# Two transformer layers: seven block products for eight in the upward projections of both MLPs

## What was changed

The weights of fc1, gate and up are laid out by pairs of feature blocks. For the pairs 2 to 7 of each (the first two pairs stay as they were), the 2x2x2 block product (two feature blocks, two halves of the contraction, two batch elements) is done by seven products of 256 columns, in Winograd's form of Strassen's method, in place of eight. GpSimd makes four sums of the weight blocks of each piece and four sums of the tokens; ScalarE and VectorE split these too; TensorE accumulates the products in two banks, P and R, with copies on ScalarE and sums on VectorE between; and halves of the downward products are put between them. New tiles take the places of old ones; the second MLP's tokens are first written to an fp32 tile.

```diff
+    def make_sums(self, pool, n):                     # class WeightStream
...
+        a11, a12, a22, a21 = [raw[:, i * QUARTER:(i + 1) * QUARTER] for i in range(4)]
+        s1, s2, s3, s4 = [out[:, i * QUARTER:(i + 1) * QUARTER] for i in range(4)]
+        pool.wait_ge(*self.arrival(n))
+        pool.wait_ge(*self.sum_freed[e])
+        pool.tensor_tensor(s3, a11, a21, ALU.subtract).then_inc(self.sum_step, 1)
+        pool.tensor_tensor(s1, a21, a22, ALU.add).then_inc(self.sum_step, 1)
+        pool.wait_ge(self.sum_step, 4 * e + 1)
+        pool.tensor_tensor(s2, a22, s3, ALU.subtract).then_inc(self.sum_step, 1)
+        pool.wait_ge(self.sum_step, 4 * e + 3)
+        pool.tensor_tensor(s4, a12, s2, ALU.subtract).then_inc(self.sum_step, 1)
...
# GpSimd
+                stream.make_sums(pool, fast0[0])
                 for t in range(TB, TT):
                     reciprocal_root(MLP0, t)
+                token_sums(m0, MLP0)
+                stream.make_sums(pool, fast0[1])
                 bias_residual(1, 0, b2)
...
# ScalarE, first MLP
+                stream.split_high(act, fast0[0])
+                stream.split_sums_high(act, fast0[0])
                 modulate(MLP0, 1, 0)
                 modulate(MLP0, 1, 1)
...
+                for q in range(FAST0, NJ // 2):
+                    keep_first(0, m0, q, FAST0, L)
+                    if q == FAST0:
+                        gelu(2)
+                        gelu(3)
+                    keep_middle(0, m0, q, FAST0, L)
+                    keep_seventh(0, m0, q, FAST0, L)
+                    stream.split_high(act, fc2_pieces[q - 1])
+                    if q + 1 < NJ // 2:
+                        stream.split_high(act, fc1_pieces[q + 1])
+                        stream.split_sums_high(act, fc1_pieces[q + 1])
+                    else:
+                        stream.split_high(act, fc2_pieces[q])
+                    gelu_pair(q)
+                    if q == ANGLES_AT + 1:
                         sines_of_angles()
...
# TensorE: one step, a pair of feature blocks (two keys in the second MLP)
+                def fast_step(n, m, q, first, stage, keys, down_key, downs, between):
...
+                    ps = next_bank(pe, "P", n, q)
...
+                        done = quarter_products(ps[:, columns(x)], stream.quarter(key, q, 0), feature_pair(0, 0), x == 0, x == width - 1)
...
+                    rs = next_bank(pe, "R", n, q)
...
+                        done = quarter_products(rs[:, columns(x)], stream.quarter(key, q, 1), feature_pair(1, 0), x == 0, x == width - 1)
...
+                    for j, part in downs[:between[0]]:
+                        half_down(m, down_key, j, part)
+                    pe.wait_ge(m.snapped, 3 * i + 1)
+                    pe.wait_ge(m.t_low, 3)
...
+                        done = quarter_products(ps[:, columns(x)], stream.sums(key, q, 2), token_sum(T2), False, x == width - 1)
...
+                    pe.wait_ge(m.summed, 3 * i + 1)
...
+                        done = quarter_products(rs[:, columns(x)], stream.sums(key, q, 3), token_sum(T3), x == 0, x == width - 1)
...
+                    for j, part in downs[between[0]:between[1]]:
+                        half_down(m, down_key, j, part)
+                    pe.wait_ge(m.snapped, 3 * i + 2)
+                    pe.wait_ge(m.t_low, 4)
...
+                        done = quarter_products(ps[:, columns(x)], stream.sums(key, q, 1), token_sum(T1), False, x == width - 1)
...
+                    pe.wait_ge(m.snapped, 3 * i + 3)
...
+                        done = quarter_products(rs[:, columns(x)], stream.quarter(key, q, 2), token_sum(T4), False, x == width - 1)
...
+                    for j, part in downs[between[1]:between[2]]:
+                        half_down(m, down_key, j, part)
+                    pe.wait_ge(m.summed, 3 * i + 2)
...
+                        done = quarter_products(ps[:, columns(x)], stream.sums(key, q, 4), feature_pair(1, 1), False, x == width - 1)
...
+                    for j, part in downs[between[2]:]:
+                        half_down(m, down_key, j, part)
...
# VectorE, first MLP
+                for q in range(FAST0, NJ // 2):
+                    block_odd_first(0, m0, q, FAST0, L, blocks0[:, 2, :])
+                    if q == FAST0:
+                        low_u(m0, 2)
+                        low_u(m0, 3)
+                    stream.split_low(dve, fc2_pieces[q - 1])
+                    if q + 1 < NJ // 2:
+                        stream.split_low(dve, fc1_pieces[q + 1])
+                        stream.split_sums_low(dve, fc1_pieces[q + 1])
+                    else:
+                        stream.split_low(dve, fc2_pieces[q])
+                    block_even_second(0, m0, q, FAST0, L, blocks0[:, 1, :])
+                    block_even_first(0, m0, q, FAST0, L, blocks0[:, 0, :])
+                    if q == ANGLES_AT:
                         angles()
+                    if q == ANGLES_AT + 2:
                         cosines()
+                    low_pair(m0, q)
...
# VectorE, second MLP
+                for q in range(FAST1, NJ // 2):
+                    block_odd_first(1, m1, q, FAST1, C, blocks1[:, 2, :, :].rearrange("p x l -> p (x l)"))
+                    if q + 1 < NJ // 2:
+                        stream.split_low(dve, gate_pieces[q + 1])
+                        stream.split_sums_low(dve, gate_pieces[q + 1])
+                        stream.split_low(dve, up_pieces[q + 1])
+                        stream.split_sums_low(dve, up_pieces[q + 1])
+                    block_even_second(1, m1, q, FAST1, C, blocks1[:, 1, :, :].rearrange("p x l -> p (x l)"))
+                    stream.split_low(dve, down_pieces[q])
+                    block_even_first(1, m1, q, FAST1, C, blocks1[:, 0, :, :].rearrange("p x l -> p (x l)"))
+                    gated_pair(q)
+                    low_pair(m1, q)
```

More of the change, by code:

```diff
@@ L41 @@
 SLOTS = 8
-ANGLES_AT = 7
-LAG0, LAG1 = 5, 3
+ANGLES_AT = 3
+FAST0, FAST1 = 2, 2
+LAG0, LAG1 = 4, 2
+SUMS = 4
+QUARTER = 2 * P
 LN_EPS = 1e-6
@@ L86, with hidden_column @@
           + mlp_pieces(["gate", "up"], "down"))
+SUMMED = [n for n, (key, at, _) in enumerate(STREAM) if key in ("fc1", "gate", "up") and at // PIECE >= (FAST0 if key == "fc1" else FAST1)]
+def hidden_column(j, k):
+    return j // 2 * PIECE + (k if j % 2 else CC + (k + 2) % CC) * P
 class WeightStream:
@@ L146, in parts, with quarter, wait_for_sums, sums @@
         return [tile[n % RING][:, at:at + width] for tile in (self.high, self.low)]
[L149 to L153, removed]
+    def quarter(self, key, q, i):
+        return self.parts(key, q * PIECE + i * QUARTER, QUARTER)
+    def wait_for_sums(self, pe, key, q):
+        pe.wait_ge(self.sum_low_ready, SUMMED.index(self.piece(key, q * PIECE)) + 1)
+    def sums(self, key, q, i):
+        e = SUMMED.index(self.piece(key, q * PIECE))
+        return [tile[e % SUMS][:, (i - 1) * QUARTER:i * QUARTER] for tile in (self.sum_high, self.sum_low)]
+def split_products(pe, out, stat, mov, first, last, shared=False):
+    pe.matmul(out, stat[0], mov[0], start=first, stop=False, skip_group_check=shared)
+    pe.matmul(out, stat[0], mov[1], start=False, stop=False, skip_group_check=shared)
+    return pe.matmul(out, stat[1], mov[0], start=False, stop=last, skip_group_check=shared)
 def wait(eng, sem, value):
@@ L184 @@
 USES += [("out1", 2), ("h", MLP1, 0, 0), ("h", MLP1, 0, 1), ("out1", 3), ("h", MLP1, 1, 0), ("h", MLP1, 1, 1)]
-USES += [(kind, j) for j in range(HALVES1, NJ) for kind in ("gate", "up")]
+USES += [(kind, j) for j in range(HALVES1, 2 * FAST1) for kind in ("gate", "up")]
+USES += [(bank, 1, q) for q in range(FAST1, NJ // 2) for bank in "PR"]
 assert len(set(USES)) == len(USES)
@@ L298, in __init__, with h32_count, h32_of @@
                 self.tile_ready = [sem(f"m{n}_tile{t}") for t in range(TT)]
+                self.products, self.snapped, self.summed = [sem(f"m{n}_{k}") for k in ("products", "snapped", "summed")]
+                self.t_sum, self.t_high, self.t_low = [sem(f"m{n}_{k}") for k in ("t_sum", "t_high", "t_low")]
+        first_product, middle_sum, seventh = rows[:, 0, :], rows[:, 1, :], mask[:, :, :].rearrange("p t l -> p (t l)")
         chunks = [(uh[:, i, :], ul[:, i, :]) for i in range(4)]
         m0, m1 = Mlp(0, LAG0, chunks + [(uh_more[:, i, :], ul_more[:, i, :]) for i in range(2)]), Mlp(1, LAG1, chunks)
+        def h32_count(stage, b):
+            return NB * WIDE_STAGES.index(stage) + b + 1
+        def h32_of(stage, b):
+            return h32_second if b and stage != ATTENTION0 else h32_first
         TAKEN = {("rows", i): (rows_taken, i + 1) for i in range(len(SECTIONS))}
@@ L316, in two_layers, with hidden_freed @@
         TAKEN |= {("kv", b): (kv_taken, b + 1) for b in range(NB)} | {("r", b, i): (a1.t_taken, 3 * b + i + 1) for b in range(NB) for i in range(3)}
-        TAKEN |= {("u", j): (m0.act_ready, j + 1) for j in range(NJ)}
```

(59 more changed lines are left out.)

270 lines of the change are left out of this document (221 added, 49 removed).

## The program it belongs to

```python
# layer 0: B=16, L=256, C=512, 16 heads, hidden size 4*C = 2048
x = x + attn(_ln(x) * (scale1 + 1.0) + shift1) * gamma1
h = _gelu_tanh((_ln(x) * (scale2 + 1.0) + shift2) @ Wfc1.T + bfc1)
x = x + (h @ Wfc2.T + bfc2) * gamma2
# layer 1: 8 query heads, 1 key/value head, rotary positions
h = ada_rms(x, time_emb, ln1_w, ln1_tw)
...
x = res + ctx @ Wo.T
h = ada_rms(x, time_emb, ln2_w, ln2_tw)
mlp = jax.nn.silu(h @ Wg.T) * (h @ Wu.T) @ Wd.T
return x + mlp
```

## The kernel as it stood

| what | value |
|---|---|
| time, median of 3 runs | 453.68 us |
| span of the profiled execution (slowest core, 6) | 452.8 us |
| that execution, all cores | 443.9 to 452.8 us |
| PE (TensorE matmul) busy | 421.4 us, 93% |
| DVE (VectorE) busy | 258.5 us, 57% |
| ACT (ScalarE) busy | 196.7 us, 43% |
| POOL (GpSimd) busy | 97.4 us, 22% |
| PE's share of the chain that ended last | 73% |
| PE busy, 160 to 240 us (first MLP) | 80.00 of 80 us, granted clock 1.00 |
| PE busy, 340 to 440 us (second MLP) | 100.00 of 100 us, granted clock 1.00 |
| POOL busy, 160 to 230 and 340 to 440 us | 0.00 us |

### One profiled run, no edit

The page is one execution under the profiler, slowest core; times in us unless marked ns, Lnnn a source line. Parts: engine busy times, 40 slices in busy tenths (PEclk is TensorE's granted clock), DMA queues, the critical chain, the costliest instruction groups (busy, mean ns, idle before and its releaser), DMA issues.

```text
span 452.8 us, 6491 instructions; the slowest of 8 cores (443.9 to 452.8 us)
## 1 busy us (share of the span) xinstructions
PE 421.4 (93%) x2380; PEld 333.6 (74%) x2380; DVE 258.5 (57%) x589; ACT 196.7 (43%) x423; POOL 97.4 (22%) x93
## 2 busy tenths in 40 slices
PE   5699997987979799999999988998999999999997
PEld 4598875765658788888887865667988888888885
DVE  0569699997876584543346777746354244244222
ACT  2155276785542394644301578721543242242220
POOL 0101235698351700000001456620000000000000
PEclk9779999996999899999999898999999999999999
DMA  5999582400001632222404130012231341330002
GB/s 150 309 210 142 157 260 115 141 1 1 2 1 38 242 93 94 93 94 69 137 2 145 44 108 33 1 48 76 68 107 47 123 122 51 108 93 1 0 0 93
DMA packets 12559, 40.97 MB, mean 90 GB/s; under 512 B 2288, under 2 KB 2544, under 8 KB 11504
## 3 DMA queue, kind: packets, MB, share of 16 engines
q1 hardware_dynamic: 12528, 40.56, 30.5%
HBM read 39.50 MB, written 1.05 MB: 90 GB/s over the span
## 4 chain that ended last, share of the span: by engine, by line
PE 73%; DVE 8%; POOL 5%; issue 5%; ACT 4%; DMA 3%; SPq 1%; POOLq 0%; DVEq 0%; ACTq 0%
PE psF L151 13%; PE psF L152 13%; PE psF L153 12%; PE psS L151 8%; PE psS L152 8%; PE psS L153 8%; DMA ring_section<-WadaT 3%; POOL prob_sb L448 2%; PE psF L789 2%; PE psF L742 2%; PE psF L354 1%; POOL x_sb L460 1%; PE psF L905 1%; PE psS L894 1%; PE psF L724 1%
## 5 line engine op out<-in xcount | busy, mean ns | idle before, releaser
L131 DVE TENSOR_TENSOR ring_low<-ring_raw,ring_high 128x1024 fp32r<-128x1024 f32 (+1 forms) x53 | 67.8, 1292 | 9.6 <-ACT ring_high L126 9.6
L448 POOL TENSOR_TENSOR prob_sb<-prob_sb,rd_sb 128x512 f32<-128x512 f32 x48 | 54.6, 1161 | 44.0 <-DVE rd_sb L1201 44.0
L152 PE MATMUL psF<-hl_sb,ring_high 128*128 128x512 f32 x160 | 63.3, 395 | 0.0
L153 PE MATMUL psF<-hh_sb,ring_low 128*128 128x512 f32 x160 | 63.2, 395 | 0.0
L151 PE MATMUL psF<-hh_sb,ring_high 128*128 128x512 f32 x160 | 63.1, 394 | 0.0
L126 ACT ACTIVATE ring_high<-ring_raw 128x1024 fp32r<-128x1024 f32 (+1 forms) x53 | 54.2, 1040 | 8.4 <-DMA ring_raw<-qkvT 8.4
L151 PE MATMUL psF<-ring_high,hh_sb 128*128 128x512 f32 (+1 forms) x112 | 45.0, 402 | 1.8 <-issue 1.0
L151 PE MATMUL psS<-ring_high,uh 128*128 128x512 f32 x112 | 44.3, 396 | 0.0
L153 PE MATMUL psS<-ring_high,ul 128*128 128x512 f32 x112 | 44.3, 396 | 0.0
L152 PE MATMUL psS<-ring_low,uh 128*128 128x512 f32 x112 | 44.3, 396 | 0.0
L437 POOL TENSOR_TENSOR rstd_sb<-var_sb,minus_half_sb 128x1 f32<-128x1 f32 x16 | 10.8, 675 | 155.2 <-DVE var_sb L1061 107.4
(11 more groups left out here) (144 smaller groups left out, 769.0 us busy)
## 6 DMA issues: line engine op xcount, KB each, us to landing
ring_section<-WadaT SPq DMA_DIRECT2D x6, 1024.0 KB, 10.0
ring_raw<-fc1T SPq DMA_DIRECT2D x8, 512.0 KB, 5.8
ring_raw<-fc2T SPq DMA_DIRECT2D x8, 512.0 KB, 5.9
ring_raw<-gateT SPq DMA_DIRECT2D x8, 512.0 KB, 4.3
ring_raw<-upT SPq DMA_DIRECT2D x8, 512.0 KB, 3.6
ring_raw<-downT SPq DMA_DIRECT2D x8, 512.0 KB, 3.5
ring_raw<-qkvT SPq DMA_DIRECT2D x6, 512.0 KB, 13.9
x_sb<-x SPq DMA_DIRECT2D x4, 256.0 KB, 11.4
```

The source lines that it names most:

```text
L131: dve.tensor_tensor(self.low[n % RING][:, 0:width], self.raw[n % RING][:, 0:width], self.high[n % RING][:, 0:width].bitcast(F32), ALU.subt ...
L152: pe.matmul(out, stat[0], mov[1], start=False, stop=False)
L153: return pe.matmul(out, stat[1], mov[0], start=False, stop=last)
L448: pool.tensor_tensor(p, p, rd[:, h % SLOTS, :].unsqueeze(2).to_broadcast([P, TB, L]), ALU.mult).then_inc(a.even_ready, 1)
```

## Forecast, written ahead of the run

TensorE was taken as the bound inside both MLPs. From 453.7 us, minus 12 saved, plus 9.5 of stalls, 3 for the later start and 1 for the buffer gave 455; predicted 454.5 us, range 446.5 to 461.

## On the chip

Run time went up by 3.6%.

The changed kernel took 469.34 us (median of 4 runs, 467.71 to 472.22) against 452.69 us for the kernel before in the same comparison: a ratio of 1.0362, 95% interval 1.03 to 1.0423. It is slower. The experiments were measured later, each beside the kernel before, which took 454.54 us beside the first four and 452.48 us beside the last two; their times are read with their ratios. Ratios use only executions whose cores all ran undisturbed, so one can differ from the quotient of the two medians, and of the four executions with the start's order alone only one (467.18 us) was undisturbed, so it has no ratio.

What follows compares the result with a forecast made beforehand.

Steps and rivals of the forecast that it cites:

- The likeliest case: Whole kernel: a time within 1% of the kernel before, given a chance of 0.43.
- The saving: Both MLPs: 42 halves (4.9 us) replace 24 wholes (5.6 us), saving 0.7 us on 18 pairs, 12 us in all.
- No stall: Second MLP: a step has 15.6 us of matmuls, the same chain of copies and sums fits, so no stall.
- The seventh product's wait: First MLP: it waits for a VectorE sum queued behind three splits; TensorE stalls 1.4 us in five steps, 0.5 in the last.
- the angles and sines: First MLP, where these are squeezed in: TensorE stalls some 2 us more.
- The chain in the first MLP: After the fourth product, ScalarE's copy and split, VectorE's three splits and sum: 5.6 us against 4.2 of other TensorE work.
- the first seven-product step: First MLP: counted as one of five steps in which TensorE stalls 1.4 us each.
- the forecast had 9.5: First MLP: all TensorE stalls together, from the five steps, the last step and the squeezed-in angles and sines, 9.5 us.
- The start: GpSimd's first weight sum precedes two reciprocal roots; weights land about 4.5 us after issue, first MLP starts 3 us later.
- The second MLP's tokens: Second MLP: its tokens pass through one more buffer, costing 1 us.

Runs made afterwards that it cites:

- the first four: Changed kernel with first MLP at eight products (450.74 us), start order moved (467.18), VectorE block sums ahead of splits (463.63), or GpSimd sums on one column (458.9).
- the last two: Changed kernel with weight sum behind the roots and block sums ahead of fc1 splits: 458.73 us; the same with GpSimd sums on one column: 445.81 us.
- the start's order alone: Changed kernel with only the first weight sum and ScalarE's two splits of it put behind the reciprocal roots: 467.18 us, one execution.

## Review

### Why the prediction was wrong

The forecast was 454.5 us with a range of 446.5 to 461, and the kernel took 469.3 (1.036 of the kernel before). The time lies outside the range. The likeliest case had been a time within 1% of the kernel before; slower by over 1% had been given 0.32.

**The main cause.** In the first MLP TensorE no longer sets the pace; it waits for the sums and splits of VectorE and GpSimd. Its stretch from the first full step to the last downward product (the body) went from 78.2 to 90.8 us, although its matmuls shrank to 74.3. With the first MLP put back to eight products and the second left with seven, the kernel took 450.7 us, 0.982 of the kernel before. With three things taken out of the changed kernel (a late weight sum ahead of the normalisation, block sums queued behind splits, and the work of GpSimd's sums, which leaves the result out too), it took 445.8 us, 0.984, with the body at 78.1. So the seven products are not at fault; what feeds them is.

**The saving (12 us counted) was right as work.** A 256-column matmul costs 0.118 us, half of a 512-column one. The second MLP's body went from 123.0 to 115.7 us: 7.3 of the 8.2 us that its twelve pairs had to give at 5.60 against 4.91 us. No stall had been expected there, and TensorE waits 0.3 us in all in it. The first MLP's 4 us are in its matmuls and invisible in its time.

**The seventh product's wait was right in kind, and not too small in sum.** The forecast had VectorE's block sum behind three splits, 1.4 us of stall in each of five steps and 0.5 in the last. The five waits measured 2.2, 0.97, 1.42, 0.82 and 0.81 us, 6.2 in all; the last two, where GpSimd is idle, are the steady ones, so the forecast was too high there. Moving the block sums ahead of the fc1 splits, and nothing else, took the body from 90.8 to 83.5 us and the kernel to 1.016 of the one before. The copy that stands behind the sine tables cost 1.4 us more, where the angles and sines had been given 2.

**The step that failed: durations taken from a time when GpSimd was idle.** The chain in the first MLP was added up with 1.25 us for a split of 1024 columns, and the sums with 0.65 for one of 256 on GpSimd. Before the change GpSimd did nothing in the first MLP from 160 us on; now it works almost without a pause from 160 to 190. There the same split takes 2.02 us, a 128x512 subtraction 1.41 where it had taken 0.69, and GpSimd's first 128x256 sums about 1.2. With GpSimd's sums cut to one column the kernel took 458.9 us (1.008): 6.3 us came off the first MLP's body and 3.6 off the stretch of the second MLP's first features, which are done in halves. The forecast had no term for either. How much of the 6.3 is the slower VectorE, and how much the time until a sum is there, no run parts. Over a third of GpSimd's busy time from 160 to 190 us (10.8 of 29.4) is old work, bias and residual sums, that the new sums had pushed there from before 156 us; what that costs was not measured either. The Trainium skill, in "SBUF — State Buffer", section "Who interferes with whom", has the rule: a VectorE instruction with two SBUF inputs contends with a GpSimd instruction that reads SBUF, and one with at most one SBUF input does not, outside some faster modes. This case's trace agrees with both halves: the subtractions above slow down, and the block sum that reads one input from PSUM takes 0.42 us with GpSimd busy and 0.42 with it idle.

**A second miss: the first seven-product step was priced as a steady one.** It has to wait for the token sums, the first weight sums and the two last separate activations at once. TensorE waited there for the low part of the sum (1.2 us), for the first block sum (2.7) and for the seventh product's (2.2), 6.1 us where 1.4 had been given. Its granted clock was 0.83 in both stretches of 10 us from 170 to 190, after these holes, against 1.00 in the kernel before. The level changes between 2.4 and 1.2 GHz, so 0.83 as a mean is a third of the stretch at the lower one, about 1.7 us each by estimate. The body lost 16.5 us over its matmuls (90.8 less 74.3) where the forecast had 9.5. On the slowest core the waits for the sums and the copy are 11.5 us and the two stretches of lower clock about 3.4, of 16.9; the rest is open.

**The start was nearly right.** The forecast let the weights land 4.5 us after their issue and the first MLP start 3 us later. GpSimd had them 6.2 us after it (the page of the kernel before has 5.8 as the median for these pieces), and the stretch from the first half product to the first full step grew by 3.8 us (17.9 to 21.7). With the first weight sum behind the reciprocal roots it was 17.3. TensorE's wait of 6.9 us for the tokens overstates the cost: with it gone, a wait of 2.6 us for the tokens' low parts showed again, as the kernel before had it (2.5 us).

**The second MLP's tokens: 1 us given for one more buffer, and 3.6 measured in another place.** The stretch of the second MLP's halves grew from 12.8 to 16.4 us, all of which went away with GpSimd's sums, while the new buffer was still there. What the buffer costs stands just ahead of it: TensorE's wait before the first half product went from 0.2 to 0.8 us. That is part of the 1.4 us by which the attention between the MLPs grew (72.6 to 74.0; 73.3 with the first MLP as before); no run isolates it.

The terms as measured: 3.8 + 12.6 + 1.4 + 3.6 - 7.3 = 14.1 us, against 15.1 from the first to the last product (304.5 to 319.6) as medians of cores, which do not add up exactly.

### What to carry to other kernels

When a change trades matmuls for sums, price the sums in the stage where they will run, with their neighbours busy; an engine that was idle before has no row there, and its neighbours' rows are from a quiet time. In an in-order list, put the short instruction that the critical engine waits for ahead of long work that is only needed a step later: here 0.42 us of sums stood behind 3.3 us of splits, and moving them ahead of two of the three gave 7.3 us. Look also at what a new sum pushes back on its own engine: here the residual sums came over 20 us later and beside the chain. Try such a trade first where a step of the critical engine is longest: the same chain fitted in the second MLP's steps of 15.5 us and did not in the first MLP's, with 10.5 us of matmuls. With seven products in the second MLP alone the kernel computed everything and took 0.982 of the time before.

### What the runs showed of the hardware that was not expected

- VectorE's subtractions with both inputs in SBUF slowed from 0.69 to 1.41 us (128x512, four of them) and from 1.22 to 2.02 us (128x1024, two) while GpSimd worked, and GpSimd's sums from 0.73 to about 1.19 us (128x256) in the same time: both engines lose.
- A VectorE sum with one input in PSUM did not slow at all: 418 ns beside GpSimd, 422 ns without it.
- In the changed kernel the granted clock was 0.55 from 150 to 160 us, the stretch in which TensorE waited most of its 6.9 us, and the filler matmuls (128x128) behind the wait took 0.42 us instead of 0.275. This filler stands behind the hole, so it ran at the lower clock itself and took 4.09 us in place of 2.4.
